# Embedding tower on eight cores: the order of the id loads and the sums of the last block of pairs

## What was changed

The ids by row are no longer the first load on SyncE's queue; they are issued from ScalarE ahead of its table load, so the ids by column are first on SyncE. The sum of the pairs of the last block that come before field 31 is taken in two parts instead of one: 51 pairs (fields up to 29) before the multiplication for field 30, and the 30 pairs of field 30 after it. With the sum of field 31's own pairs the block has three parts. TensorE waits for both early parts.

```diff
         @block.sync
         def _(sp):
-            sp.dma_start(rows_i[:, :], ids_rows).then_inc(rows_in, 16)
             sp.dma_start(cols_i[:, :], ids_cols).then_inc(cols_in, 16)
             sp.dma_start(consts_sb[:, :], consts).then_inc(consts_in, 16)
...
-            def add_earlier_terms(t):
-
-
-                dve.wait_ge(paired, pairs_done(t, F - 2))
-                a = EARLIER_PAIRS
-                nc.vector.tensor_reduce(summed[:, 0:a], products(t, LAST)[:, 0:a, :], AX.X, ALU.add).then_inc(summed_earlier, 1)
+            def add_earlier_terms(t, m):
+
+
+                dve.wait_ge(paired, pairs_done(t, m))
+                a, b = 0 if m < F - 2 else EARLIER_PAIRS - m, EARLIER_PAIRS if m == F - 2 else EARLIER_PAIRS - m - 1
+                nc.vector.tensor_reduce(summed[:, a:b], products(t, LAST)[:, a:b, :], AX.X, ALU.add).then_inc(summed_earlier, 1)
 
             def multiply(m, t0, t1):
 
-                if m == F - 1 and (t0, LAST) in SUMS:
-                    add_earlier_terms(t0)
+                if m >= F - 2 and (t0, LAST) in SUMS:
+                    add_earlier_terms(t0, m - 1)
...
                     if k == LAST:
-                        pe.wait_ge(summed_earlier, 1)
+                        pe.wait_ge(summed_earlier, 2)
...
         @block.scalar
         def _(act):
 
+            act.dma_start(rows_i[:, :], ids_rows).then_inc(rows_in, 16)
             nc.scalar.activation(table_load[:, :], ones[:, 0:1], ACT.Abs)
             act.wait_ge(consts_in, 16)
```

## What the kernel has to compute

```python
e = jnp.stack([tbl_0[ids[:, 0]], ..., tbl_31[ids[:, 31]]], axis=1)    # 2048 x 32 fields x 16
row, col = _pair_indices(32)                                         # 496 pairs of fields
z = jnp.sum(e[:, row, :] * e[:, col, :], axis=2)                     # 2048 x 496
h = jnp.concatenate([z, dense_ctx], axis=1)                          # 2048 x 512
h = jnp.maximum(h @ W_top1 + b_top1, 0.0)                            # 512 x 512
h = jnp.maximum(h @ W_top2 + b_top2, 0.0)                            # 512 x 256
y = h @ W_top3                                                       # 256 x 1
```

## Where the time went without the edit

| | before |
|---|---|
| median of 3 runs | 60.68 us (60.38 to 60.86) |
| the profiled execution's own time | 60.08 us |
| its span on the slowest core (core 3) | 58.3 us |
| spans of the other seven cores | 57.0 to 57.4 us |
| mean granted TensorE clock, core 3 | 0.883 |
| the same, the other cores | 0.970 (core 2 0.940, core 4 0.911) |
| busy, share of the span: PE, GpSimd, VectorE, ScalarE | 82%, 69%, 61%, 30% |
| GpSimd's share of the chain that ended last | 60% |
| VectorE's idle time before `prod` multiplications that a gather ended | 6.2 us |

### Its profile

How to read it: one execution, slowest core, us unless ns; L and a number is a source line. 1 busy time by engine, 2 the same in 40 slices (tenths; PEclk the granted TensorE clock), 3 DMA queues, 4 the chain that set the end, 5 groups by cost and what they waited for, 6 DMA issues and landing times.

```text
span 58.3 us, 889 instructions; the slowest of 8 cores (57.0 to 58.3 us)
## 1 busy us (share of the span) xinstructions
PE 47.9 (82%) x315; PEld 40.9 (70%) x315; DVE 35.6 (61%) x76; ACT 17.6 (30%) x45; POOL 40.0 (69%) x57
## 2 busy tenths in 40 slices
PE   4975499999999970089999999999997996299960
PEld 1332377977789920089999999999995992099910
DVE  1079700478699929982999999994479089431110
ACT  4506936229968200011101001100126132122040
POOL 2058889988888888988888998888889850000000
PEclk9999955899999999855558999999999999965699
DMA  0558999998510100000000000101000000000000
GB/s 0 60 50 192 253 263 275 334 328 231 168 12 6 17 4 2 6 6 6 11 6 3 2 6 6 6 6 17 6 2 3 6 6 0 6 0 0 0 0 0
DMA packets 2956, 3.35 MB, mean 58 GB/s; under 512 B 707, under 2 KB 2056, under 8 KB 2952
## 3 DMA queue, kind: packets, MB, share of 16 engines
q1 hardware_dynamic: 2120, 3.09, 20.1%
q0 software_dynamic: 832, 0.21, 4.5%
HBM read 3.30 MB, written 0.00 MB: 57 GB/s over the span
## 4 chain that ended last, share of the span: by engine, by line
POOL 60%; issue 10%; DMA 9%; PE 9%; DVE 4%; POOLq 2%; ACT 2%; SPq 1%
POOL emb L259 40%; POOL spacer L264 20%; DMA emb<-in_tbl,cols_i 5%; PE wide L469 5%; DMA cols_i<-in_ids_cols 4%; PE wide L463 3%; DVE prod L315 2%; POOLq L111 2%; DVE summed L323 1%; PE turned L476 1%; ACT h L613 1%; SPq L236 1%; PE turned L454 1%; ACT feat L570 0%; ACT y L616 0%
## 5 line engine op out<-in xcount | busy, mean ns | idle before, releaser
L259 POOL DMA_INDIRECT emb<-in_tbl,cols_i x26 | 27.0, 1039 | 6.7 <-issue 4.1
L315 DVE TENSOR_TENSOR prod<-emb 128x320 f32<-128x320 f32 (+24 forms) x43 | 21.6, 538 | 7.3 <-DMA emb<-in_tbl,cols_i 6.2
L454 PE MATMUL turned<-consts_sb,prod 128*128 128x128 f32 (+1 forms) x104 | 15.3, 315 | 4.0 <-DVE prod L315 3.6
L454 PEld LDWEIGHTS turned<-consts_sb,prod 128*128 128x128 f32 (+1 forms) x104 | 14.7, 200 | 4.6 <-DVE prod L315 4.0
L413 PE MATMUL wide<-tbl_sb,onehot 128*128 128x128 f32 (+1 forms) x76 | 12.2, 317 | 0.8 <-DMA tbl_sb<-in_small_tbl 0.8
L264 POOL MEMSET spacer<- 128x448 f32 x26 | 12.7, 488 | 0.0
L413 PEld LDWEIGHTS wide<-tbl_sb,onehot 128*128 128x128 f32 x76 | 10.8, 212 | 2.3 <-DMA tbl_sb<-in_small_tbl 1.1
L306 DVE COPY_PREDICATED wide<-bits,wide 128x128 f32<-128x128 int32 (+7 forms) x17 | 7.1, 450 | 5.2 <-PE wide L413 4.9
L463 PE MATMUL wide<-feat,w_sb 128*128 128x128 f32 x64 | 8.5, 287 | 0.4 <-ACT feat L570 0.4
L463 PEld LDWEIGHTS wide<-feat,w_sb 128*128 128x128 f32 x64 | 7.9, 199 | 0.5 <-ACT feat L570 0.5
L570 ACT COPY feat<-turned 128x128 f32<-128x128 f32 (+1 forms) x8 | 2.1, 266 | 17.2 <-PE turned L454 17.2
(11 more groups left out here) (33 smaller groups left out, 18.4 us busy)
## 6 DMA issues: line engine op xcount, KB each, us to landing
w_sb<-in_w SPq DMA_DIRECT2D x1, 1024.0 KB
tbl_sb<-in_small_tbl SPq DMA_DIRECT2D x2, 256.0 KB, 4.8
w_sb<-in_w SPq DMA_DIRECT2D x1, 512.0 KB
tbl_sb<-in_small_tbl SPq DMA_DIRECT2D x1, 480.0 KB
emb<-in_tbl,cols_i POOLq DMA_INDIRECT x26, 2.3
tbl_sb<-in_small_tbl SPq DMA_DIRECT2D x1, 192.0 KB
tbl_sb<-in_small_tbl SPq DMA_DIRECT2D x1, 160.0 KB
consts_sb<-in_consts SPq DMA_DIRECT2D x1, 69.5 KB
```

The source lines that it names most:

```text
L259: nc.gpsimd.indirect_dma_start(out=emb[:, t, LARGE_PLACE[f] * D:(LARGE_PLACE[f] + 1) * D], out_offset=None, in_=tables[f], in_offset=bass. ...
L315: return nc.vector.tensor_tensor(prod[:, t0:t1, r:r + m, :], a, b, ALU.mult)
L454: last = nc.tensor.matmul(into[0:rows, 0:P], src[:, d, :] if terms > 1 else summed[:, :], ident, is_transpose=True, start=(d == 0), stop=( ...
```

## A guess before measuring

It took one long chain of 26 gathers on GpSimd as the bound. 0.39 us from the loads and 0.5 us from the divided sum made 0.9 us less, so 59.8 us, range 59.2 to 60.5.

## Timing with the edit

The kernel now needs 3.2% less time.

The changed kernel took 58.74 us (58.59 to 59.47, 4 runs), the kernel before 60.55 us (60.38 to 60.86, 4 runs): a ratio of 0.968, 95% interval 0.958 to 0.978, 1.8 us less. The profiled execution took 58.80 us.

A forecast was written before the change was run, and what follows sets the result against it.

The forecast's parts named there:

- step on the divided sum: At the end: 51 pairs fit VectorE's idle wait, so the last multiplication waits only for its gather, 0.5 us earlier.
- step on the loads: At the start: ids by column, issued first, land 0.39 us earlier, and every later gather on GpSimd with them.
- step on the clock: Across TensorE's stretches: new gaps elsewhere could make the clock fall more often, a further 1 us; slower had chance 0.07.

## Looking back

### Why the prediction was wrong

**The direction was right and the size was half.** It said 59.8 us in a range of 59.2 to 60.5, 0.9 us less; measured were 58.74 us, 1.8 us less. One term of its sum, 0.39 us by the loads, did not come, and one that it did not put in, about 1 us by TensorE's clock, did.

**The main cause of the outcome is the shorter gap of TensorE ahead of the last transpose, after which its clock stays at 2.4 GHz in the final layers of the core that was the slowest.** In the unchanged kernel's profile the slowest core had a gap of 1.41 us, then a granted clock of 0.50, and its last 16 matmuls took 2.96 us; after the change the gap is 0.71 to 0.88 us on the six cores where TensorE still waits, and they take 1.90 or 1.91 us on every core. Of the 1.8 us this gives about 1.0. With TensorE's last two gaps in the unchanged kernel merely filled with unread matmuls, and no wait shortened, the time fell from 60.31 to 59.34 us. With the gap put back into the changed kernel by 0.57 us of unneeded work on VectorE, the time rose from 58.74 to 60.55 us, about three times as much as the work, so some 1.2 us is not that work. (Filling both gaps also removes falls in an earlier stretch, so that 1.0 us belongs to both. With the last gap alone filled the clock was kept in the final layers, and the kernel took 60.15 us against 60.55, as the added matmuls delayed two late cores.)

**The step on the divided sum held.** It said that the sum of 51 of the 81 earlier pairs takes 1.00 us inside VectorE's wait for a gather, that the sum of the other 30 takes 0.65, that the last multiplication then waits for its gather, and that this gives 0.5 us. Measured: 1.00, 0.65, a wait of 0.23 us for the gather, and 0.52 us in the mean of the cores. That it is less than the 0.85 us by which the sum is shorter was read rightly: the gather lands later than the sum would end. With the sum alone divided and the loads as before the kernel took 59.17 us, 1.4 of the 1.8 us.

**The step on the loads failed.** It said that the ids by column, issued first, land 0.39 us earlier and every gather with them. They landed at the same time: the first gather began at a mean of 3.83 us before and 3.82 after, and with the order of the loads changed alone also at 3.83. The profiles of the experiments say the same: means of 3.73 to 3.83 us in four kernels with the old order and 3.80 to 3.83 in four with the new. The reasoning took the 2.20 us from issue to landing as fixed. It was read on one core, the earliest of the eight (the others had 2.32 to 2.60), and after the change it was 2.47 to 3.04. The Trainium skill, page "DMA: Bandwidth & Descriptors", section "Anatomy of one DMA", gives a fixed cost of about 2.0 us for a DMA from GpSimd. The gathers here, which are issued there, took 2.3 us from issue to landing (the median of core 3), near to it. The loads are issued from SyncE, and their time was not fixed: its mean went from 2.43 to 2.80 us when they were issued earlier. What held the landing back (the two loads at once, or the start of the queues) was not separated. With the loads changed alone the kernel took 59.99 us against 60.55, ratio 0.978 to 0.996, though the gathers did not start earlier; its slowest cores took 57.6 to 58.3 us in three executions. Whether that is the loads' doing is open.

**The step on the clock had the right mechanism and the wrong sign.** The prediction read that the slowest core took 58.3 us at a clock of 0.883 and the others 57.0 to 57.4, and named more clock falls, 1 us, as the way to a slower kernel. (The mean clock of a core does not say where it fell: another core had a mean of 0.911 and took 57.3 us, with 1.00 in its final layers.) What it missed is that this 1 us was already in the time to be beaten. Its sum was taken from the path of a core that waits for gathers, while the time is that of the slowest of eight, and in 20 of the 21 executions of the kernel before whose cores are listed the slowest took 58.2 us or more. Every step that shortens TensorE's last gap had to be priced at its path and at the chance that one core of eight no longer falls. In the four executions of the changed kernel the slowest took 57.0, 57.7, 56.9 and 56.8 us.

The parts are 0.5 us by the wait, about 1.0 us by the clock and nothing by GpSimd's start. The rest, some 0.3 us, is not explained: it is no more than what the runs of one kernel differ by (60.31 and 60.55 us for the kernel before on two chips), but the loads changed alone gave more than that, so a share of theirs is not ruled out. The time from the start of the first gather to that of the last was 42.6 us in the mean before and 42.3 after, and 42.4 in two kernels with the gathers and sums of before.

### What to carry to other kernels

Where the time is that of the slowest of several cores, compare its last stage with that of a median core line by line before pricing anything: here the same 16 matmuls took 2.96 us on one and 1.90 on the other, and that difference was worth more than the wait that the change removes. A gap of TensorE ahead of a dense final stage is priced twice, as idle time and as the clock that the stage after it gets. And a load's time to landing is read on all cores, as an earlier issue at the start of a kernel need not land earlier.

### What was not expected of the hardware

- Behind a gap of TensorE of 1.2 to 1.45 us the granted clock fell to 0.50 on some cores and not on others with the same gap: on 6 of 22 cores in three profiles (the kernel before, the loads changed alone, and the gap put back into the changed kernel, which had four of the six). Behind gaps of 0.7 to 0.9 us it fell on none of 20 cores in three other profiles. What decides between two cores with the same gap was not found.
- Adding matmuls made a kernel faster: eight that nobody reads, placed in TensorE's last two gaps, took it from 60.31 to 59.34 us.
- A DMA issued 0.39 us earlier at the start of the kernel landed at the same time: from issue to landing it took 2.80 us in the mean of eight cores instead of 2.43.
